# A two-layer language-model tower on one core: gathers into four buffers, preparations moved, some operands turned by TensorE, new orders of work

## What was changed

- The gathers go round four buffers (`RING = 4`), each with its own semaphore; the word rows go straight into the tile's residual buffer. A gather waits for the sum of the tile four before it, less one.
- Loads and setup work are moved: the P weights are loaded after tile 0's gather, their splitting comes after tile 0's first normalisation, the products of the folded output weight stand ahead of tile 0's `qk`, the R and W1 loads after the `qT` transfer of tile 0, the W2 load after the `PT` transfer of tile 1.
- For the operands P of tile 0, o of tiles 0, 1 and 15, M and r of tiles 14 and 15 (eight in all) the ScalarE copy, GpSimd subtraction and transposing DMA are replaced by two TensorE transposes, a ScalarE copy and a VectorE subtraction out of PSUM.
- `near` moves from VectorE to ScalarE.
- `START`, `STRETCH`, `PLACE`, the PSUM banks and the filler products (`WARM`) have new values, so the order on every engine is new; filler products are 16 in place of 34. Rope's sum (`rot`) of a tile also waits for the low half (`rl`) of the tile before.

```diff
+RING = 4
 WARM = {
-    "rqk": {15: 3},
-    "s1": {15: 3},
-    "mk2": {15: 5},
+    "Ftr": {15: 1},
+    "pvT": {13: 1},
+    "m1": {12: 3, 14: 2, 15: 1},
     "s2": {15: 2},
-    "pvx": {15: 6},
-    "m2": {13: 2, 15: 10},
-    "m1": {15: 3},
+    "m2": {15: 6},
 }
+BY_PE = {
+    "P": (0,), "o": (0, 1, 15), "M": (14, 15),
+    "r": (14, 15),
+}
+def taken(op, t):
+    if op in FOR_PE:
+        return t in BY_PE[FOR_PE[op]]
+    return op not in FOR_DMA or t not in BY_PE[FOR_DMA[op]]
...
-        emb = sb("emb", [P, 2, D])
+        emb = sb("emb", [P, RING, D])
...
             def load_b():
-                sp.wait_ge(g_ok, 48)
             def load_r():
-                sp.wait_ge(T_ok["P"], 16)
...
-                    if t == 0:
-                        load_r()
+                    if t == 1:
+                        load_w2()
...
                     if t == 0:
-                        load_m()
+                        load_r()
+                        load_w1()
...
-            matrix("P", wqkT, "wqkT")
-            matrix("P", wvT, "wvT")
-            get("P", row["qk"][:, :], A["bqk"].partition_broadcast(BR))
...
+            sp.wait_ge(g_ok[0], 48)
+            matrix("P", wqkT, "wqkT")
+            matrix("P", wvT, "wvT")
+            get("P", row["qk"][:, :], A["bqk"].partition_broadcast(BR))
...
-                wait(g, e2_ok, t)
+                wait(g, e2_ok, t - RING + 1)
...
+                slot = t % RING
+                tables = ((h_of(t), A["word"], ids[:, 0, t:t + 1]), (emb[:, slot, :], A["pos"], ids[:, 1, t:t + 1]),
...
+                if op == "Ptr":
+                    wait(pe, xn_ok["P"], t + 1)
+                    free("T_P", T_ok["P"], 16 * t)
+                    free("ml2_ok", ml2_ok, issued["m1"])
+                    free("ex1_ok", ex1_ok, issued["mk1"])
+                    for c in range(KC):
+                        last = pe.transpose(PS[:, BANK["Ptr"], c * P:(c + 1) * P], xn["P"][:, c * P:(c + 1) * P], ident[:, :])
+                    last.then_inc(lo_ok["P"], 1)
+                    issued["Ptr"] = t + 1
+                elif op == "qk":
                     if t == 0:
                         pe.wait_ge(v_set, 5)
                         pe.wait_ge(rows_zero, 1)
                         pe.wait_ge(g_const, 23)
+                        setup_o1()
+                        setup_o2()
...
+                elif op == "Pe":
+                    wait(a, lo_ok["P"], t + 1)
+                    wait(a, qk_ok, t)
+                    wait(a, v_ok, t)
+                    copy(xT["P"][:, 0:KC, :].rearrange("p c n -> p (c n)"), PS[:, BANK["Ptr"], 0:D]).then_inc(hi_ok["P"], 1)
...
+                elif op == "PV":
+                    wait(v, hi_ok["P"], t + 1)
+                    v.tensor_tensor(xT["P"][:, KC:, :].rearrange("p c n -> p (c n)"), PS[:, BANK["Ptr"], 0:D],
+                                    xT["P"][:, 0:KC, :].rearrange("p c n -> p (c n)"), ALU.subtract).then_inc(T_ok["P"], 16)
```

More of the change, by code:

```diff
@@ L68 @@
[L68 to L71, removed]
@@ L94 @@
     "POOL": "g e2 Ers esc eh Prs Plo qel onl Frs dist gsl hgl Rrs rot rl rol Mrs Mlo".split(),
-    "DVE": "Est Eag Enm Pst Pag Pnm qlo diag kmx kmr kb kd ctxt qmx qb qd ctl od on hP Fst Fag Fnm FT nd2 top near tix gap gt ws hg hF Rst Rag Rnm RT rc rs1 rs2 ngm rd ro hR Mst Mag Mnm ml1 ml2 ob".split(),
-    "ACT": "Exn Pxn Phi qhi sq ke kp va qe1 qe2 cth onh Fxn Fhi xsq tpf sec gsh hgh Rxn Rhi rh1 rh2 rh3 vr ex1 ex2 oh roh Mxn Mhi mh1 mh2".split(),
-    "PE": "qk v fK kmxT kbc ctx fQ o of Ftr prt fh y Rtr rqk rv mk1 s1 mk2 s2 pvx pvT wo m1 m2".split(),
+    "DVE": "Est Eag Enm Pst Pag Pnm PV qlo diag kmx kmr kb kd ctxt qmx qb qd ctl od on oV hP Fst Fag Fnm FT nd2 top tix gap gt ws hg hF Rst Rag Rnm RT rc rs1 rs2 ngm rd ro rV hR Mst Mag Mnm MV ml1 ml2 ob".split(),
+    "ACT": "Exn Pxn Phi Pe qhi sq ke kp va qe1 qe2 cth onh oe Fxn Fhi xsq near tpf sec gsh hgh Rxn Rhi rh1 rh2 rh3 vr ex1 ex2 oh roh re Mxn Mhi Me mh1 mh2".split(),
+    "PE": "Ptr qk v fK kmxT kbc ctx fQ o ont of Ftr prt fh y Rtr rqk rv mk1 s1 mk2 s2 pvx pvT rot_ wo Mtr m1 m2".split(),
 }
 BANK = {
[3 rows of a table removed]
[3 rows of a table added]
+    "Mtr": 0, "rot_": 2,
 }
 WARM = {
-    "rqk": {15: 3},
-    "s1": {15: 3},
-    "mk2": {15: 5},
+    "Ftr": {15: 1},
+    "pvT": {13: 1},
+    "m1": {12: 3, 14: 2, 15: 1},
     "s2": {15: 2},
-    "pvx": {15: 6},
-    "m2": {13: 2, 15: 10},
-    "m1": {15: 3},
-}
-TERN_BANK = 5
-SET_BANK = 4
+    "m2": {15: 6},
+}
+BY_PE = {
+    "P": (0,), "o": (0, 1, 15), "M": (14, 15),
+    "r": (14, 15),
+}
+FOR_PE = {
+    "Ptr": "P", "Pe": "P", "PV": "P", "ont": "o", "oe": "o", "oV": "o",
+    "Mtr": "M", "Me": "M", "MV": "M", "rot_": "r", "re": "r", "rV": "r",
+}
+FOR_DMA = {
+    "Phi": "P", "Plo": "P", "PT": "P", "onh": "o", "onl": "o", "onT": "o",
+    "Mhi": "M", "Mlo": "M", "MT": "M", "roh": "r", "rol": "r", "roT": "r",
+}
+TERN_BANK = 4
+SET_BANK = 2
+def taken(op, t):
+    if op in FOR_PE:
+        return t in BY_PE[FOR_PE[op]]
+    return op not in FOR_DMA or t not in BY_PE[FOR_DMA[op]]
 def due(engine):
@@ L124, in place @@
         return START[t] + STRETCH[t] * PLACE[op][0 if t < FIRST else 2 if t >= LAST else 1]
-    return sorted(((op, t) for op in ENGINE[engine] for t in range(TILES)), key=lambda x: (place(*x), x[1]))
+    return sorted(((op, t) for op in ENGINE[engine] for t in range(TILES) if taken(op, t)), key=lambda x: (place(*x), x[1]))
 def wait(eng, sem, count):
@@ L307, in program @@
         rows_zero = sem("rows_zero"); ge_set = sem("ge_set"); proj_zero = sem("proj_zero"); proj_in = sem("proj_in")
-        g_const = sem("g_const"); a_set = sem("a_set"); v_set = sem("v_set"); p_set = sem("p_set")
+        g_const = sem("g_const"); a_set = sem("a_set"); v_set = sem("v_set")
         q_set = sem("q_set")
-        set_ps = sem("set_ps"); tern_ps = sem("tern_ps")
+        set_ps = sem("set_ps")
+        g_ok = [sem(f"g_ok_{n}") for n in range(RING)]
         T_ok = {x: sem(f"T_ok_{x}") for x in "PFRMor"}
@@ L411, in step @@
                     sp.dma_start_transpose(hgT[:, :, :], hgs[:, :]).then_inc(hgT_ok, 16)
+                elif op == "rT1":
+                    wait(sp, rl_ok, t + 1)
+                    wait(sp, rh2_ok, t + 1)
+                    wait(sp, s2_ok, t)
+                    sp.dma_start_transpose(rT[:, 0:HP, :], split[:, 0:H * SLOT]).then_inc(rT1_ok, 16)
                 elif op == "rT2":
@@ L540, in step @@
                     wait(g, rh3_ok, t)
+                    wait(g, rl_ok, t)
                     g.tensor_tensor(rot[:, :, :].rearrange("p h d -> p (h d)"), rc[:, :], rs[:, :], ALU.add).then_inc(rot_ok, 1)
@@ L807, in step @@
                         quantise(1, 1)
+                elif op == "oV":
+                    wait(v, hi_ok["o"], t + 1)
+                    v.tensor_tensor(xT["o"][:, KC:, :].rearrange("p c n -> p (c n)"), PS[:, BANK["ont"], 0:D],
+                                    xT["o"][:, 0:KC, :].rearrange("p c n -> p (c n)"), ALU.subtract).then_inc(T_ok["o"], 16)
                 elif op == "hP":
@@ L840, in step @@
                     v.max(top[:, :], nd2[:, :]).then_inc(top_ok, 1)
-                elif op == "near":
-                    wait(v, top_ok, t + 1)
-                    wait(v, dist_ok, t)
-                    v.tensor_scalar(near[:, :], top[:, 0:2], -1.0, None, ALU.mult).then_inc(near_ok, 1)
                 elif op == "tix":
@@ L862, in step @@
                                            op0=ALU.is_equal, op1=ALU.add).then_inc(gt_ok, 1)
+                elif op == "ws":
+                    wait(v, sec_ok, t + 1)
+                    v.tensor_scalar(wsum[:, 0:1], second[:, :], 1.0, None, ALU.add).then_inc(ws_ok, 1)
+                    wait(v, ws_ok, 2 * t + 1)
+                    v.reciprocal(wsum[:, 1:2], wsum[:, 0:1]).then_inc(ws_ok, 1)
                 elif op == "hg":
@@ L948, in step @@
                         .then_inc(nm_ok["M"], 1)
+                elif op == "ml1":
+                    wait(v, mh1_ok, t + 1)
+                    v.scalar_tensor_tensor(out=ms[:, 1, 0:512], in0=PS[:, BANK["m1"] + 0, :], scalar=0.0,
+                                           in1=ms[:, 0, 0:512], op0=ALU.max, op1=ALU.subtract).then_inc(ml1_ok, 1)
                 elif op == "ml2":
@@ L961, in step @@
                                            op1=ALU.add).then_inc(ob_ok, 1)
+                elif op == "rV":
+                    wait(v, hi_ok["r"], t + 1)
+                    v.tensor_tensor(xT["r"][:, KC:, :].rearrange("p c n -> p (c n)"), PS[:, BANK["rot_"], 0:D],
+                                    xT["r"][:, 0:KC, :].rearrange("p c n -> p (c n)"), ALU.subtract).then_inc(T_ok["r"], 16)
+                elif op == "MV":
+                    wait(v, hi_ok["M"], t + 1)
+                    v.tensor_tensor(xT["M"][:, KC:, :].rearrange("p c n -> p (c n)"), PS[:, BANK["Mtr"], 0:D],
```

(161 more changed lines are left out.)

299 lines of the change are left out of this document (139 added, 160 removed), and 43 rows, old and new, of tables (BANK, PLACE).

## What the kernel has to compute

```python
h = layernorm(word_emb[x] + pos_emb[itok] + type_emb[mask]) * gamma + beta
# P: attention by random features (16 heads, 44 features)
n = layernorm(h); q, k, v = heads(n @ Wq.T + bq), heads(n @ Wk.T + bk), heads(n @ Wv.T + bv)
qp, kp = exp(features(q) - max) + eps, exp(features(k) - max) + eps
o = (qp @ (kp.T @ v)) / (qp @ sum(kp))
h = h + relu((o @ Wo.T + bo) @ Wfc.T + bfc)
# F: the two nearest of 32 prototypes choose low-rank experts
n = layernorm(h); top2 = nearest(n, prototypes)
h = h + sum(w[i] * (A[i] @ (B[i] @ n) + bias[i]) for i in top2)
# R: causal softmax attention with rotary positions, 16 heads of 16
n = layernorm(h); h = h + softmax(mask(rope(n @ Wq) @ rope(n @ Wk).T) / 4) @ (n @ Wv) @ Wo
# M: feed-forward 256 -> 1024 -> 256 with ternary weights
n = layernorm(h); h = h + relu(n @ ternary(W1).T + b1) @ ternary(W2).T + b2
```

## Where the time went without the edit

| what | value |
|---|---|
| time, median of 3 runs | 512.83 us |
| profiled execution, its own time | 511.58 us |
| span of the profiled execution | 509.9 us |
| mean granted clock of TensorE | 0.906 |
| TensorE matmul busy | 397.6 us (78%) |
| VectorE / ScalarE / GpSimd busy | 361.0 / 260.7 / 257.3 us |
| DMA queue of transposes and loads, share of 16 engines | 62.5% |
| chain that ended last: PE / DMA / DVE | 26% / 20% / 20% |
| the same chain: SyncE queue / issue / ACT / POOL | 10% / 11% / 6% / 6% |

### Its profile

The page is one execution under the profiler, slowest core; times in us unless marked ns, Lnnn a source line. Parts: engine busy times, 40 slices in busy tenths (PEclk is TensorE's granted clock), DMA queues, the critical chain, the costliest instruction groups (busy, mean ns, idle before and its releaser), DMA issues.

```text
span 509.9 us, 11434 instructions
## 1 busy us (share of the span) xinstructions
PE 397.6 (78%) x3764; PEld 262.3 (51%) x3794; DVE 361.0 (71%) x997; ACT 260.7 (51%) x563; POOL 257.3 (50%) x350
## 2 busy tenths in 40 slices
PE   3234655669787989899998989898979787867785
PEld 1013434346465666666666666665656555424343
DVE  4434499997877978888988988988868665633131
ACT  2015473355655748485666748484737453422220
POOL 6662454665665758585756757564525251412010
PEclk9757578698998989999999999999989998988699
DMA  6668515163957576899888788788885755454363
GB/s 178 171 182 215 84 21 107 24 135 70 149 101 124 105 136 137 146 136 151 148 146 139 149 135 146 140 129 152 128 140 91 117 98 114 75 84 63 72 104 93
DMA packets 198490, 61.62 MB, mean 121 GB/s; under 512 B 190048, under 2 KB 195840, under 8 KB 198432
## 3 DMA queue, kind: packets, MB, share of 16 engines
q1 hardware_dynamic: 196848, 56.57, 62.5%
q0 software_dynamic: 1584, 4.33, 3.1%
HBM read 11.85 MB, written 2.36 MB: 28 GB/s over the span
## 4 chain that ended last, share of the span: by engine, by line
PE 26%; DMA 20%; DVE 20%; issue 11%; SPq 10%; ACT 6%; POOL 6%; DVEq 0%; ACTq 0%; POOLq 0%
PE PS L1200 9%; DMA rTm<-split 9%; PE PS L1509 3%; DMA rT<-split 3%; DMA mT<-stage_r 3%; DVE split L920 2%; SPq L389 2%; SPq L429 2%; SPq L411 2%; PE PS L1496 2%; PE PS L1564 2%; SPq L406 2%; DMA hgT<-hgs 2%; PE PS L1420 2%; SPq L416 2%
## 5 line engine op out<-in xcount | busy, mean ns | idle before, releaser
L920 DVE TENSOR_REDUCE split<-PS 128x16 f16<-128x2048 f32 x16 | 36.7, 2296 | 12.0 <-PE PS L1474 12.0
L535 POOL TENSOR_TENSOR rstdR<-rstdR,consts 128x1 f32<-128x1 f32 x16 | 8.7, 545 | 70.6 <-DVE rstdR L893 70.6
L1200 PE MATMUL PS<-wqkT_hi,xTP 128*128 128x512 f16 x64 | 25.6, 443 | 15.4 <-DMA xTP<-xsP 15.4
L997 ACT ACTIVATE xnR<-hres,nmeanR,rstdR 128x256 f32<-128x256 f32 x16 | 9.6, 600 | 49.7 <-DVE nmeanR L897 49.7
L541 POOL TENSOR_TENSOR stage_f<-stage_f 128x512 f32<-128x512 f32 x16 | 20.2, 1266 | 27.4 <-DVE stage_f L915 27.4
L1564 PE MATMUL PS<-w2q,mT 128*128 128x256 f16 x256 | 30.6, 273 | 4.3 <-DMA mT<-stage_r 4.0
L1546 PE MATMUL PS<-w1q,xTM 128*128 128x512 f16 x128 | 32.8, 379 | 0.9 <-DMA xTM<-xsM 0.9
L1420 PE MATMUL PS<-faT_hi,hgT 128*128 128x256 f16 x128 | 27.5, 302 | 6.6 <-DMA hgT<-hgs 6.3
L1152 ACT ACTIVATE vr<-PS 128x256 f32<-128x256 f32 x16 | 6.1, 384 | 50.8 <-PE PS L1200 50.8
L1210 PE MATMUL PS<-proj_hi,qkT 128*128 128x176 f16 x128 | 23.7, 249 | 8.7 <-DVE qd L764 8.5
L1564 PEld LDWEIGHTS PS<-w2q,mT 128*128 128x128 f16 x256 | 24.5, 98 | 9.3 <-DMA mT<-stage_r 3.0
(11 more groups left out here) (290 smaller groups left out, 1394.7 us busy)
## 6 DMA issues: line engine op xcount, KB each, us to landing
out<-outb SPq DMA_DIRECT2D x16, 128.0 KB
w<-in_w1T SPq DMA_DIRECT2D x1, 1024.0 KB, 5.1
w<-in_w2T SPq DMA_DIRECT2D x1, 1024.0 KB, 8.4
stage_p<-in_wqkT SPq DMA_DIRECT2D x1, 512.0 KB, 4.0
stage_f<-in_fbT SPq DMA_DIRECT2D x1, 512.0 KB, 5.1
stage_f<-in_faT SPq DMA_DIRECT2D x1, 512.0 KB, 5.8
stage_r<-in_rwqk SPq DMA_DIRECT2D x1, 512.0 KB, 3.7
rT<-split SPq DMA_TRANSPOSE x32, 3.3
```

The costliest lines, as they stand in the source:

```text
L920: v.tensor_reduce(slots(48)[:, 0:H, 0].rearrange("p (c j) -> p j c", j=4), PS[:, BANK["mk1"]:BANK["mk1"] + 4, :].rearrange("p j (c k) -> p ...
L1200: last = pe.matmul(dst, xT[x][:, xp, :], wp[:, c, :], start=(n == 0), stop=(n == 3 * KC - 1 and bias is None))
```

## Measured

Faster: a run takes 1.7% less time than it did.

The kernel after takes 501.54 us, the median of 10 runs (498.49 to 504.06); the kernel before, run again beside it, 512.15 us (506.01 to 516.25, 10 runs). The ratio is 0.9833, 95% interval 0.9789 to 0.9877. A ratio leaves disturbed runs out, so it need not be the ratio of the medians.

What follows compares the result with a forecast made beforehand. The prediction took the kernel to be bound by latency where the change acts; 3 (gathers) + 10 (turns) + 2 (tail queue) - 2 (preparations, later loads) = 13 us less, 512.8 to 500 us, with 486 to 512 in 8 of 10 cases.

Steps and rivals of the forecast that it cites:

- the gathers: At the front, four buffers let gathers run ahead: 3 us gained, estimated as half of tile 1's 6.12 us wait.
- the two turns at the front: P and o of tile 0 turned by TensorE, each on the path and gaining about 2.5 us.
- the two at the end: r and M of tile 15 turned by TensorE, each on the path and gaining about 2.5 us.
- the queue of the tail: Last tiles queue for the one mT buffer; the new order may take 2 us of that.
- the price of the moved preparations: At the front, products now ahead of tile 0's first one, and weights loaded later, cost about 2 us.
- four that lie on the path: Turns of P and o of tile 0, r and M of tile 15: about 2.5 us each, together 10 us.
- o of tile 15: Near the end, its turn by TensorE was expected to fall mostly under other work, outside the four counted.
- The full pipeline: Mid-run, TensorE busy 38.2 of 40 us at clock 1.00: nearly only fewer products could help; the change removes none.
- The strongest way to the other side: New order delays about 12 full tiles 0.7 us each, fills no faster, eats turn gains: 519 us; slower overall 0.13.
- the 3 us of the filling: Pipeline filling at the front: the 3 us expected from four gather buffers, lost if the order fills no faster.

## Afterwards

### Why the prediction was right, and where it was not

The forecast was 500 us; 501.54 us was measured, a gain of 10.6 us by the medians against 13 forecast. That the two lie so close is in part luck. Of the terms of the sum, the gathers (3 us), the two turns at the front (5 us), the two at the end (5 us) and the queue of the tail (2 us) gave nothing where they were expected, the price of the moved preparations (2 us) was 4 to 6 us, and what made the gain, a new order of the drain that works together with the turns, was hardly in the sum. Errors on both sides nearly cancelled.

**The main cause.** The gain is made in the drain, by the new order of work. The rTm, the transfer that turns the masked keys in the R stage, serves as the milestone of each tile. Those of tiles 13 and 15 start 36.1 us apart in place of 45.7 us, and these 9.6 us are the whole difference of the profiled spans (509.9 and 500.3 us); tile 13 reaches that point at the same time in both kernels (423.8 and 423.5 us), and the last stretch takes 40.4 and 40.6 us. Each engine does its list strictly in order. Before, TensorE opened tile 15's R stage behind the last score products of tile 14, which wait for a 4.9 us transfer; after, it opens it 5.3 us ahead of them, and VectorE does its 2.3 us row maximum after the next tile's F stage and not before it. With fifteen such operations moved back, and the turns left in, the kernel took 514.4 us, 12.8 us more, and no gain was left; part of that is a granted clock of 0.80 in place of 0.91 between tiles 13 and 15. The page "PSUM — Partial Sum Buffer" of the Trainium skill, section "Engine vs sequencer instructions", says that the queues of ScalarE, VectorE and GpSimd are strict first in, first out, and that matmuls start and complete in program order; the runs agree, since a changed list alone moved the end by 12.8 us.

**What the drain's order needs.** Put into the kernel before by itself, it made that slower: 522.4 us. There a late step of tile 14's F stage comes 42.5 us after the rTm of tile 11, as in before (42.4 us), and the row maximum of tile 13 waits for it; in all six kernels with the new orders that step comes after 37.2 to 38.9 us, whether or not TensorE does the turns. So the order ahead of the drain has to bring that stage early. The turns are needed too: with all eight done by DMA, in a mended queue, the kernel took 517.0 us, 15.4 us more (13.1 us by the spans). None of the parts is the cause by itself, and their numbers must not be added. The drain's order, the early F stage and the turns were not put together on the kernel before, so that these three are enough is not shown.

**The turns, forecast as 10 us from four that lie on the path.** That turns by TensorE can lie on the path was right; which ones, and what they are worth, was not. For r and M of tile 15 the forecast had 5 us. The last stretch is no shorter than before, where both go by DMA (40.6 and 40.4 us); in the new order, where the last tiles follow each other faster, doing r and M of tiles 14 and 15 by DMA costs 7.3 us (508.9 us), with 47.7 us for that stretch. The forecast held that o of tile 15 falls under other work; it does not. Its product starts 2.0 us after the turn begins by TensorE and 3.6 us by DMA, and by DMA the rTm of tiles 12 and 13 start 30.2 us apart in place of 26.5. For P and o of tile 0 it had 5 us. P of tile 0 loses in this kernel: its last step stands in VectorE's list behind the splitting of the folded weight, so that tile 0's first product starts at 37.35 us, and at 34.11 us with a DMA turn. With the preparations put back the same turn takes 2.4 us, against 5.4 us in the kernel before, so there it gains 3.0 us. What the turns of tiles 0 and 1 do together is not settled: the first rTm started at 123.9 and 127.3 us by DMA, and at 122.0, 122.9 and 123.4 us by TensorE. The page "VectorE: DVE Perf Modes" of the Trainium skill, section "The three transpose paths", gives 390 ns for a 128x128 turn of bfloat16 by TensorE and 1309 ns by DMA. The traces agree in direction: two float32 turns took 0.44 us, and a transfer of four float16 blocks 2.5 to 2.6 us.

**The gathers, forecast as 3 us.** This step failed. The wait did leave the chain (tile 1's rows are summed at 21.04 us, before at 23.40), but the first rTm starts 5.4 us later than before, not earlier, because the preparations took its place. With these put back, tile 1's rows are summed at 23.04 us, 0.4 us earlier than before, and tile 0's at 17.70 us, 3.2 us later, as tile 1's gather stands ahead of that sum in GpSimd's list and waits there for its table. The gathers alone were not run.

**The price of the moved preparations, forecast as 2 us together with the later loads.** It is 4 to 6 us. With loads and splitting put back the kernel took 495.4 us, 6.2 us less by the medians, 4.6 us by the spans and 3.9 us by the ratios to before (0.9756, 0.9672 to 0.9839, against 0.9833), and tile 0's first product started at 29.4 us in place of 37.4. The forecast saw the products that now stand ahead of it, and not that the low halves are split on VectorE, in the same list as the tile's own steps.

**The queue of the tail, forecast as 2 us.** Nothing: the last stretch is as long as before. In TensorE's list the first products of M for tile 13 still stand behind tile 15's attention, and then three rounds of the transfer mT follow, 6.5 and 7.4 us apart.

**The full pipeline.** The forecast held that in the middle nearly only fewer products could help, as TensorE is busy 38.2 of 40 us at a granted clock of 1.00. But from tile 0 to tile 11 the old order took 254.7 and 255.0 us in two kernels, and the new one 246.3, 249.3 and 251.7 us in three with the same code up to there. These 3 to 9 us are what makes the late front good. Whether the order, the `near` step on ScalarE, the banks or the gathers give them was not run; nor was what the fewer filler products do.

The strongest way to the other side, an order that costs each of about 12 full tiles 0.7 us more, did not come, as these times show. Its 519 us were also summed too low: 500 us and 8.4 us, with the 10 us of the turns and the 3 us of the filling given back, make 521 us.

### What to carry to other kernels

Follow one milestone of every tile through both traces before weighing any operation; it says in which stretch the time changed, and a gain of 10 us can hide a loss of 4 to 6. In a drain, the question for each in-order list is whether the next tile's stage is opened before or behind this tile's wait for a transfer; opening it early pays only if that stage and its operands are ready, so see first when they come. Preparations "moved out of the way" stay in somebody's list: look at each engine for what stands between the first tile's steps.

### What the runs showed that was not expected

- A lead at the front passes through a pipeline that looks full. TensorE was busy 38.4 of 40 us in the middle, yet the kernel with the preparations put back, which started its first rTm 6.7 us earlier, ended 4.6 us earlier in the traces and 6.2 us earlier by the medians.
- A turn by TensorE can be later than one by DMA. For P of tile 0 the transfer was issued at 28.64 us, tile 0's first product started at 34.11 us, and the next transfer, of q and k, was issued at 40.1 us; with TensorE doing the turn the product started at 37.35 us and that transfer was issued at 41.98 us, since the turn's last step, 0.4 us on VectorE, had to wait its place.
- Two entries in SyncE's list, an mT transfer not yet ready and a 128 KB store, ahead of a smaller transfer held the rounds of mT 12 us apart; with the smaller transfer ahead of them they were 9.0 and 6.7 us apart.
